# Attention output normalised in rows with inverses spread by DMA, output projection at the end of slot 0

## The diff under test

The values and the ones are interleaved in `v_ones`, so that even rows of `o_sum` hold values and odd rows the sum of their head. Two DMAs take the values of a group into rows of `attn` and its sums into a compact tile of 32 columns; VectorE inverts two groups at once, SyncE writes the inverses to DRAM and reads them back spread over 16 rows each, and VectorE multiplies a slot later. The rounding reads this product from SBUF. The transposes of `o_sum` and `attn` go. The order of the uses of the two `misc` banks is new, and the output projection moves from pairs 2 and 4 of slot 0 to pair 4 of slot 0 and pair 0 of slot 1.

```diff
-MISC_BEFORE = (0, 3, 5, 7)
-MT, OT = 0, 1
-XT, WO = (2, 4), (3, 5)
-QK = (2, 3)
-VP, AT = (2, 5), (3, 4)
-MISC_PER_BATCH = 10
+MT = (0, 4, 8, 11)
+XT, WO = (1, 2), (3, 5)
+QK = ((6, 7), (9, 10))
+VP = (12, 13)
+MISC_PER_BATCH = 7
...
+            def take_values(n, g):
+                k, rows_ = g // 2, slice(64 * (g % 2), 64 * (g % 2) + 64)
+                sp.wait_ge(osum_ok, GROUPS * n + g + 1)
+                wait(sp, attn_ok, KC * (n - 1) + k + 1)
+                sp.dma_start(sums[k][rows_, :], o_sum[g % 2][1:P:32, :]).then_inc(taken[g], 16)
+                sp.dma_start(attn[k][rows_, 0, :], o_sum[g % 2][0:P:2, :]).then_inc(taken[g], 16)
+            def spread_inverses(n, k):
+                inverses = io["inverses"][k]
+                sp.wait_ge(recip_ok, KC * n + k + 1)
+                sp.dma_start(inverses, sums[k][:, :]).then_inc(inverse_out[k], 16)
+                sp.wait_ge(inverse_out[k], 16 * (n + 1))
+                sp.dma_start(attn[k][:, 1, :], inverses.unsqueeze(1).to_broadcast([PAIRS, HD, T])).then_inc(inverse_in[k], 16)
...
+                if there(b - 1):
+                    take_values(b - 1, 1)
+                n = b - 2
                 if there(n):
...
+                    sp.wait_ge(misc_ok[WO[1] % 2], misc_uses_before(b, WO[1]) + 1)
+                    sp.dma_start(x1_d[n], res[par][:, :, :]).then_inc(x1_out[par], 16)
+                if there(b - 1):
+                    spread_inverses(b - 1, 0)
+                for tile in range(2):
+                    if there(b - 1):
+                        take_values(b - 1, 2 + tile)
...
+                if there(b - 1):
+                    spread_inverses(b - 1, 1)
+                if there(b):
+                    take_values(b, 0)
...
-                    ins = act.activation(v_ones[n % 2][:, 2 * j + t, :, 0:HD],
+                    ins = act.activation(v_ones[n % 2][:, 2 * j + t, :, 0:2 * HD:2],
...
-                        if s == 3 and u in (5, 9) and there(b - 1):
-                            round_attn(b - 1, 0 if u == 5 else 1)
+                        if s in (0, 2) and u == 4 and there(b - 2 + s // 2):
+                            round_attn(b - 2 + s // 2, 1 - s // 2)
...
-                            wait(act, ot_ps, n_pv - 1)
+                            before = b + v - (vg < 2)
+                            if there(before):
+                                act.wait_ge(taken[(vg + 2) % GROUPS], 32 * (before + 1))
...
+            def invert_sums(n, k):
+                for g in (2 * k, 2 * k + 1):
+                    dve.wait_ge(taken[g], 32 * (n + 1))
+                dve.reciprocal(sums[k][:, :], sums[k][:, :]).then_inc(recip_ok, 1)
+            def normalise_values(n, k):
+                dve.wait_ge(inverse_in[k], 16 * (n + 1))
+                dve.tensor_tensor(attn[k][:, 0, :], attn[k][:, 0, :], attn[k][:, 1, :], ALU.mult).then_inc(norm_ok, 1)
+            def rest_of_values(n, k):
+                dve.wait_ge(athi_ok, KC * n + k + 1)
+                wait(dve, wo_ps, 2 * n)
+                dve.tensor_tensor(attn_lo[k], attn[k][:, 0, :], attn_hi[k].bitcast(F32), ALU.subtract).then_inc(attn_ok, 1)
...
+                        if s in (1, 3) and u == 2 and there(b - 1):
+                            invert_sums(b - 1, s // 2)
+                        if s in (0, 2) and u == 3 and there(b - 2 + s // 2):
+                            normalise_values(b - 2 + s // 2, 1 - s // 2)
+                        if s in (0, 2) and u == 6 and there(b - 2 + s // 2):
+                            rest_of_values(b - 2 + s // 2, 1 - s // 2)
...
-                        if s == 0 and u in (5, 9) and there(b - 2):
-                            n, j = b - 2, 0 if u == 5 else 1
+                        if s == 1 and u in (1, 3) and there(b - 2):
+                            n, j = b - 2, u // 2
                             dve.wait_ge(wo_ps, 2 * n + j + 1)
...
+                        if (s, pair) in ((0, 4), (1, 0)):
                             if there(b - 2):
-                                project_out(misc_free(b, s, WO[j]), b - 2, j)
+                                project_out(misc_free(b, WO[s]), b - 2, s)
```

More of the change, by code:

```diff
@@ L57, in wait_apart, with misc_uses_before @@
     eng.sem_inc(passed, 1)
-def misc_uses_before(b, slot, order):
-    return (b + 1) * MISC_PER_BATCH + MISC_BEFORE[slot] + order // 2
+def misc_uses_before(b, order):
+    return (b + 1) * MISC_PER_BATCH + order // 2
 def unit_of(b, s, u):
@@ L124, in attention_phase @@
     o_sum = [sb(f"o_sum{i}", [P, T]) for i in range(2)]
-    recip = sb("recip", [P, 16])
-    attn = [sb(f"attn{i}", [P, NT, C]) for i in range(2)]
+    sums = [sb(f"sums{k}", [P, 32]) for k in range(KC)]
+    attn = [sb(f"attn{k}", [P, 2, T]) for k in range(KC)]
     attn_hi_all, attn_lo_all = sb("attn_hi", [P, KC * T], F32R), sb("attn_lo", [P, KC * T], F32R)
@@ L152, in attention_phase @@
         sem(n) for n in ("stats_ok", "aggr_ok", "var_ok", "rstd_ok", "mmr_ok", "xhat_ok"))
-    xt_ps, qk_ps, v_ps, mx_ps, ex_ps, pv_ps, ot_ps, mt_ps, at_ps, wo_ps = (
-        sem(n) for n in ("xt_ps", "qk_ps", "v_ps", "mx_ps", "ex_ps", "pv_ps", "ot_ps", "mt_ps", "at_ps", "wo_ps"))
+    xt_ps, qk_ps, v_ps, mx_ps, ex_ps, pv_ps, mt_ps, wo_ps = (
+        sem(n) for n in ("xt_ps", "qk_ps", "v_ps", "mx_ps", "ex_ps", "pv_ps", "mt_ps", "wo_ps"))
+    taken = [sem(f"taken{g}") for g in range(GROUPS)]
+    inverse_out, inverse_in = ([sem(f"inverse_{a}{k}") for k in range(KC)] for a in ("out", "in"))
+    norm_ok, attn_ok = sem("norm_ok"), sem("attn_ok")
     hi_ok, exp_ok, osum_ok = sem("hi_ok"), sem("exp_ok"), sem("osum_ok")
@@ L172, in iterations @@
             body(b, b // 2, b % 2)
-    mask_in = attn[0][:, 1:NT, :].rearrange("p t c -> p (t c)")[:, 0:MASK_COLS]
-    c_t, e_t, d_t, silu = (attn[0][:, 0, 64 * i:64 * i + KC * NB].rearrange("p (k b) -> p k b", k=KC) for i in range(4))
+    staged = attn[0][:, :, :].rearrange("p a t -> p (a t)")
+    mask_in = staged[:, C:C + MASK_COLS]
+    c_t, e_t, d_t, silu = (staged[:, 64 * i:64 * i + KC * NB].rearrange("p (k b) -> p k b", k=KC) for i in range(4))
     w_mod = probs[0][:, 0:6, :].rearrange("p u n -> p (u n)").rearrange("p (k n) -> p k n", k=KC)
@@ L181, in attention_phase @@
            probs[1][:, 4:6, :].rearrange("p u n -> p (u n)"), probs[1][:, 6:8, :].rearrange("p u n -> p (u n)")]
-    over = attn[1][:, :, :].rearrange("p t c -> p (t c)")
+    over = attn[1][:, :, :].rearrange("p a t -> p (a t)")
     under = probs[0][:, 6:8, :].rearrange("p u n -> p (u n)")
@@ L256, in body @@
                     sp.dma_start(gate[q][:, :], mod_rows[n, 2 * C:3 * C].partition_broadcast(P)).then_inc(gate_in[q], 16)
-                n = b + 1
+                if there(b - 1):
+                    take_values(b - 1, 1)
+                n = b - 2
                 if there(n):
[L259 to L265, removed]
+                    sp.wait_ge(misc_ok[WO[1] % 2], misc_uses_before(b, WO[1]) + 1)
[5 more added lines that the diff above has]
+                        take_values(b - 1, 2 + tile)
+                    n = b + 1
+                    if there(n):
+                        q = (par + 1) % 2
+                        wait(sp, ex_ps, GROUPS * UNITS * (n - 1))
+                        for order in QK[tile]:
+                            sp.wait_ge(misc_ok[order % 2], misc_uses_before(b, order) + 1)
                         for st, hi, lo, lo_row in ((q_st, "q_hi", "q_lo", 1), (k_st, "k_hi", "k_lo", 2)):
@@ L314, in body @@
                     if there(b + m):
-                        pool.wait_ge(misc_ok[0], misc_uses_before(b, s, MT) + 1)
+                        pool.wait_ge(misc_ok[MT[s] % 2], misc_uses_before(b, MT[s]) + 1)
                         wait_apart(pool, ex_ps, GROUPS * UNITS * (b + m - 1), passed[0])
@@ L371, in round_qk @@
                     wait(act, stacked[tile], 6 * 16 * n)
-                act.activation(dense["k_hi" if j else "q_hi"][:, tile, :], misc[QK[j] % 2][:, :], ACT.Copy).then_inc(hi_ok, 1)
+                act.activation(dense["k_hi" if j else "q_hi"][:, tile, :], misc[QK[tile][j] % 2][:, :], ACT.Copy).then_inc(hi_ok, 1)
             def round_attn(n, k):
-                act.wait_ge(at_ps, KC * n + k + 1)
+                act.wait_ge(norm_ok, KC * n + k + 1)
                 wait(act, wo_ps, 2 * n)
-                act.activation(attn_hi[k], misc[AT[k] % 2][:, :], ACT.Copy).then_inc(athi_ok, 1)
+                act.activation(attn_hi[k], attn[k][:, 0, :], ACT.Copy).then_inc(athi_ok, 1)
             def copy_values(n, j):
@@ L562, in body @@
                             wait(dve, max_in[mg % 2], 32 * (2 * (b + m) + mg // 2))
[L563 to L579, removed]
+                            dve.tensor_scalar(neg_max[mg % 2][:, :], misc[MT[s] % 2][0:16, 0:P], -1.0, None,
+                                              ALU.mult).then_inc(misc_ok[MT[s] % 2], 1)
+                        if s in (1, 3) and u == 2 and there(b - 1):
```

(48 more changed lines are left out.)

## The computation

```python
mod = (silu(c) @ wmod).reshape(32, 6, 1, -1)
sa, ca, ga, sb, cb, gb = ...
h = layernorm(x) * (1 + ca) + sa
q, k, v = split(h @ Wqkv)
logits = q @ k.T / sqrt(16) + slope[head] * (j - i)        # causal
out = softmax(logits) @ v                                   # per head
x = x + ga * (out @ Wout)
h = layernorm(x) * (1 + cb) + sb
x = x + gb * ffn(h)      # layernorm, ternary w1, gelu, layernorm, ternary w2
```

## Baseline

| what | value |
|---|---|
| time, median of 3 runs | 2401.68 us (2401.6 to 2403.91) |
| the profiled execution: its time, its span | 2402.36 us, 2400.6 us |
| TensorE busy over the span | 2269.1 us (95%), 23622 matmuls |
| VectorE, ScalarE, GpSimd busy | 71%, 68%, 36% |
| granted TensorE clock, mean | 0.981 of full speed |

### One profiled run, no edit

The page is one execution under the profiler, slowest core; times in us unless marked ns, Lnnn a source line. Parts: engine busy times, 40 slices in busy tenths (PEclk is TensorE's granted clock), DMA queues, the critical chain, the costliest instruction groups (busy, mean ns, idle before and its releaser), DMA issues. The chain is left out here.

```text
span 2400.6 us, 59846 instructions
## 1 busy us (share of the span) xinstructions
PE 2269.1 (95%) x23622; PEld 1649.9 (69%) x23622; DVE 1698.9 (71%) x4089; ACT 1633.7 (68%) x2958; POOL 863.7 (36%) x1013
## 2 busy tenths in 40 slices
PE   4999999999999999999999999994899999999997
PEld 2566666666666666666666666662699999999996
DVE  4777777777777777777777777763777777777764
ACT  3566676667666766667666766661788888888873
POOL 2222222223222322223222322222566666666643
PEclk8899999999999999999999999997899999999999
DMA  7223422332233322342233323213233333332221
GB/s 247 83 82 107 133 84 83 110 127 95 83 110 107 114 84 87 107 136 85 84 110 123 98 83 106 91 56 116 82 93 92 89 96 96 95 94 90 69 60 47
DMA packets 184394, 235.93 MB, mean 98 GB/s; under 512 B 19858, under 2 KB 127890, under 8 KB 183860
## 3 DMA queue, kind: packets, MB, share of 16 engines
q1 hardware_dynamic: 174916, 227.64, 29.1%
q0 software_dynamic: 9200, 4.47, 0.8%
HBM read 92.33 MB, written 35.85 MB: 53 GB/s over the span
## 5 line engine op out<-in xcount | busy, mean ns | idle before, releaser
L422 ACT ACTIVATE probs<-ex_bank 128x512 f32<-128x512 f32 x1280 | 700.9, 595 | 355.5 <-PE ex_bank L686 351.5
L658 PE MATMUL mx_bank<-k_st,q_st 63*128 63x256 f32 (+2 forms) x2048 | 586.5, 374 | 16.8 <-DVE row_max L551 11.6
L673 PE MATMUL ex_bank<-q_st,k_st 64*128 64x256 f32 (+2 forms) x2048 | 576.3, 370 | 16.4 <-ACT probs L422 15.6
L658 PEld LDWEIGHTS mx_bank<-k_st,q_st 63*128 63x128 f32 x2048 | 307.8, 187 | 181.2 <-issue 59.4
L319 POOL DMA_DIRECT2D q_st<-neg_max x256 | 141.4, 555 | 747.1 <-PE ex_bank L686 632.3
L551 DVE TENSOR_REDUCE row_max<-mx_bank 128x1 f32<-128x512 f32 x512 | 331.1, 684 | 83.8 <-PE mx_bank L686 82.4
L1176 DVE SCALAR_TENSOR_TENSOR f_ulo<-ut_ps,gain,f_uhi 128x512 fp32r<-128x512 f32 x256 | 192.3, 751 | 193.7 <-ACT f_uhi L1045 193.6
L779 PE MATMUL pv_bank<-probs,v_ones 128*32 128x512 f32 (+3 forms) x4096 | 328.5, 439 | 0.3 <-ACT probs L422 0.3
L673 PEld LDWEIGHTS ex_bank<-q_st,k_st 64*128 64x128 f32 x2048 | 298.9, 185 | 42.1 <-ACT probs L422 35.7
L554 DVE TENSOR_REDUCE row_max<-mx_bank 128x1 f32<-128x384 f32 x512 | 280.7, 548 | 0.0
L686 PE MATMUL mx_bank<-masks 64*128 64x64 bf16 (+1 forms) x3584 | 278.3, 197 | 0.0
(11 more groups left out here) (158 smaller groups left out, 4942.9 us busy)
## 6 DMA issues: line engine op xcount, KB each, us to landing
q_st<-dense_q_hi SPq DMA_DIRECT2D x128, 256.0 KB, 2.5
k_st<-dense_k_hi SPq DMA_DIRECT2D x128, 256.0 KB, 3.2
x<-in_x SPq DMA_DIRECT2D x32, 512.0 KB, 5.6
q_st<-dense_q_lo SPq DMA_DIRECT2D x64, 256.0 KB, 2.5
k_st<-dense_k_lo SPq DMA_DIRECT2D x64, 256.0 KB, 3.4
res<-in_x SPq DMA_DIRECT2D x32, 512.0 KB, 4.1
x_rows<-res SPq DMA_DIRECT2D x32, 512.0 KB, 4.5
f_x<-x_rows SPq DMA_DIRECT2D x32, 512.0 KB, 3.8
```

The source lines that it names most:

```text
L422: act.activation(probs[g % 2][:, u, :], ex_bank[u % 2][:, :], ACT.Exp).then_inc(exp_ok, 1)
L658: pe.matmul(bank[:, at:at + keys], q_st[q][rows, pair, P * block_:P * block_ + P], k_st[q][rows, pair, 0:keys], start=(half == 0), stop=False)
L673: pe.matmul(bank[:, at:at + T - first], k_st[q][rows, pair, P * keys:P * keys + P], q_st[q][rows, pair, first:T], start=(half == 0), stop= ...
```

## A guess before measuring

TensorE, almost without a gap, was taken to bound the attention phase: 4.0 - 1.8 - 1.6 = 0.6 us a batch, times 32 about 20 us gained, giving 2382 us, range 2340 to 2435.

## On the chip

New time over old: 1.0364, so slower.

The changed kernel takes 2488.43 us against 2402.8 us before, measured side by side: a ratio of 1.0364, with an interval of 1.0351 to 1.0378. It is 85.6 us slower. The profiled execution of after has a span of 2486.1 us.

The account below looks back on a forecast made before the run.

Parts of the forecast that it names:

- The size of the wait: Slot 1, second half of the output projection: TensorE stands still 1.8 us a batch until VectorE empties its bank.
- The credit of 4.0 us a batch: Attention phase, on the path: removed transposes of sums 2.4 us, two waits about 0.3 each, transposes of normalised values 1.1.
- ScalarE in slot 0: Ahead of the seventh exponential, a rounding of about 0.6 us comes in; of 2.1 us, 0.5 gained, 1.6 lost.
- The rival named: Slot 2, every batch: inverses late behind 512 KB residual store, some 2 us wait, about 2445 us; slower overall 0.35.
- The DMA chain of the sums: Attention phase: the DMA path of the sums has a slot for its way; no time was charged for it.

## Looking back

### Why the prediction was wrong

The forecast was 2382 us, a gain of 20 us from 4.0 us a batch of TensorE work and waits removed against 1.8 us of a new wait and 1.6 us that ScalarE would keep from being gained. The measured time was 2488 us, 85.6 us slower than before. In what follows the time of a slot is that from one transpose of the maxima on TensorE to the next.

**The main cause** of the slowdown is the new wait together with what it does to TensorE's clock. The second half of the output projection needs the PSUM bank that holds the first half, and VectorE frees it only by an addition that stands behind two reductions and a negation of the next slot. TensorE stands still for 1.78 us in every batch, 57 us in all, and the slower clock behind it costs about 30 us more. With that one addition moved ahead of them, to the end of slot 0, and all the rest of the change kept, the kernel took 2405.4 us against 2403.4 us before, a ratio of 1.0007 (0.9997 to 1.0016).

**The size of the wait was right.** Forecast at 1.8 us a batch from the durations of the three VectorE instructions ahead of the release, it measured 1.78 us.

**The clock was missing from the sum.** TensorE's granted clock was 1.00 all through the middle of the attention phase before (78 to 1636 us). After the stand of 1.78 us it fell to 0.50 in two batches of three, so that the projection's matmuls started 0.21 us apart instead of 0.12, and slot 1 lasted 15.7 us instead of 14.2. With the wait filled by unused products the projection started no earlier, but the clock stayed at 1.00 and the time fell to 2461.4 us, a ratio to before of 1.0239 instead of 1.0364: the clock is worth about 30 us (27 by the medians). The Trainium skill, "TensorE: Matmul & The Clock Gate", section "What's actually happening", says that the lower clock is the default and that activity releases it; the trace agrees (0.50 after the stand, 1.00 with the products in it). The forecast priced the stand by its length alone.

**The credit of 4.0 us a batch is the step that failed most:** 1.8 us of it was not there. It counted as gain all the TensorE time of the removed transposes, because TensorE worked "almost without a gap". Of the sum's four sets of transposes at 0.59 us and two waits of 0.3 us, slots 2 and 3 should have given 1.8 us, and another 1.1 us was to come from the two sets for the normalised values in slot 3. Slot 2 gave 0.09 us (11.68 to 11.59) and slot 3 0.98 us (12.57 to 11.59): about what the transposes of the normalised values were counted at, and next to nothing for those of the sums. At the start of slots 2 and 3 VectorE is behind, with a rounding and two reductions, and TensorE must wait for the first of these before the second scores of its next pair; in slot 0 it waits there for ScalarE. The transposes had filled that time. With unused products, which put the next scores off by 0.46 us, at their place in slots 0, 2 and 3, the kernel took 2484.0 us, no more than the 2488.4 us without them. The trace before had shown it too: in slot 2 the scores behind the transposes start at 1007.76 us, just when VectorE is done with the first of two reductions that take 1.28 us from 1007.03 us on. That slot 3's gain is the transposes of the normalised values is read from its size; no run put them back. In slot 1 the half projection came into the place of the transposes: with the early addition that slot is 0.86 us longer than before, for 1.6 us of projection (1037.82 to 1039.45 us).

**ScalarE in slot 0** was seen rightly by the traces, though no run tested it: it took the rounding in, its wait of 0.70 us ahead of the seventh exponential went, and the slot gained 0.25 us where 0.5 was forecast.

By slot, forecast against measured change a batch: slots 2 and 3 together -2.8 and -1.1 us, slot 0 -0.5 and -0.25, slot 1 +2.7 (the wait of 1.8 and half a projection of 1.5, less transposes of 0.6) and +3.7; the 1.0 us too little is the clock, on the mean of all batches. The sums are -0.6 and +2.4 us; of the 3.0 us between them, 1.8 are credit for time that was already free, 0.2 slot 0, and 1.0 the clock.

**The rival named**, inverses that come back late behind the store of the residual rows in every batch, did not come about: between the start and the end of the phase VectorE's multiplication never waited for them. That rival was priced at 2445 us, and the range ended at 2435, below the forecast's own rival; the measured time lies beyond both because the unforeseen clock and the credit that wasn't there both point the same way.

**The DMA chain of the sums**, which by the forecast "has a slot for its way", has it in the middle of the phase and not at its end. The batches don't account for 8 us of the 86: from the last transpose of the maxima to the end of the kernel it took 789.9 us before and 797.4 us after. The last batch shows most of them. From its last copy to `o_sum` to the output projection the kernel before took 5.5 us, the changed kernel 11.6 us, 9.4 us of which VectorE waits for the two DMAs that bring the values and the inverses. The forecast had no term for the end of the pipeline.

With the early addition a batch is 0.46 us shorter than before, yet the whole is not faster. The last transpose of the maxima comes 8.7 us earlier (1602.0 against 1610.7 us), but from there to the end it takes 798.1 us against 789.9; from the last copy to `o_sum` to the projection it takes 11.4 us, so the open DMA chain is most of this too. What is left open: why the first two batches together, and the last one, are each some 2 us longer with the early addition than before, and whether another way for the last batch's sums would turn the 0.46 us a batch into a gain. Neither was tried.

### What to carry to other kernels

Removing work from the busiest engine pays only where the next instruction could have started: look at what the instruction behind the removed one waits for, and if that is an engine which is behind at that moment, the removed work was filler. When a second use of a PSUM bank is scheduled, walk the queue of the engine that frees it and put the release ahead of work that isn't urgent. The Trainium skill, "Perfetto Trace Analysis", section "Matmuls", asks that independent groups of matmuls rotate through banks so that emptying one overlaps the next group; both halves of the projection were on one bank, and the trace shows the 1.78 us that followed, while moving the release alone was enough here. Price a stand of TensorE with the clock that it may cost: here 57 us of waiting drew about 30 us of slower matmuls behind it. And look at the last batch apart: a chain of DMAs that the next batch's work hides in the middle of a pipeline stands open at its end, here for about 6 us.

### What the runs showed of the hardware

A stand of TensorE of 1.78 us, with full work before and after it, was enough for the granted clock to fall to 0.50 in 20 of 30 batches; in the other 10 the same stand left no trace, as in the batch at 1040 us, where it stayed at 1.00. It was 20 of 30 again in the run with unused products in the other three slots, where the same stand of 1.78 us remains. With the addition moved so that the stand is gone, the clock was 1.00 from 130 to 1590 us. With unused products in the wait, of which 0.45 us was left, it stayed at 1.00 in all 30, and the kernel was 27 us faster (2461.4 against 2488.4 us) with 448 more matmuls (23302 against 22854).
